# Values of attention in three blocks for every two quads, in place of four

## The edit

The blocks of two successive quads are cut anew. Their 2 x 512 query columns are put end to end and cut at 341 and 682, which gives three blocks in three of four steps: 341 columns of the first quad, 171 of the first with 170 of the second, 342 of the second. The pair of quads on a diagonal (512 and 256 columns) is cut at 384 into two blocks. The middle block has eight matmuls, four for each part. The waits on `pv_done` now count these blocks; the copy of the accumulator and the turning of its sums follow one and three steps after the unit's new last block.

```diff
--- before.py
+++ after.py
@@ -89,13 +89,32 @@
     shift_at = {step_of_entry[last_entry[u]] + 4: u for u in range(NU)}
     assert len(split_at) == len(shift_at) == NU
 
-    def values_step(q, half):
-
+    BLOCKS, block_at, last_block = [], {}, {}
+    for q in range(0, NQ, 2):
         u, jq = QUADS[q]
-        return 2 * (q + BEHIND) + (half if jq < 2 * UNITS[u][1] + 1 else 0)
-
-    copy_at = {values_step(last_quad[u], 1) + 1: u for u in range(NU)}
-    sums_at = {values_step(last_quad[u], 1) + 3: u for u in range(NU)}
+        diag = jq == 2 * UNITS[u][1]
+        cuts = (0, 384) if diag else (0, CH * 2 // 3, CH * 4 // 3)
+        ends = cuts[1:] + (CH + (HALF if diag else CH),)
+        for n, (first, end) in enumerate(zip(cuts, ends)):
+            block = []
+            if first < CH:
+                block.append((q, first, min(end, CH)))
+            if end > CH:
+                skip = HALF if diag else 0
+                block.append((q + 1, max(first - CH, 0) + skip, end - CH + skip))
+            for part in block:
+                last_block[part[0]] = len(BLOCKS)
+            block_at[2 * (q + BEHIND) + n] = len(BLOCKS)
+            BLOCKS.append(block)
+
+    block_step = {n: s for s, n in block_at.items()}
+
+    def values_step(q):
+
+        return block_step[last_block[q]]
+
+    copy_at = {values_step(last_quad[u]) + 1: u for u in range(NU)}
+    sums_at = {values_step(last_quad[u]) + 3: u for u in range(NU)}
     assert len(copy_at) == len(sums_at) == NU
 
 
@@ -123,21 +142,10 @@
 
         return CH if b < c else (t + 1) * P
 
-    def value_cols(c, jq, k, half):
-
-        first = 0 if c == 0 and jq == 0 else exp_col(c, 2 * jq + k)
-        return max(first, half * HALF), (half + 1) * HALF
-
-    def halves(q):
-
-        u, jq = QUADS[q]
-        return [1] if jq == 2 * UNITS[u][1] + 1 else [0, 1]
-
-    product_of, products = {}, 0
-    for q in range(NQ):
-        for half in halves(q):
-            products += 1
-            product_of[q, half] = products
+    def value_cols(c, jq, k, first, end):
+
+        zeroed = c == 0 and jq == 0
+        return max(first, 0 if zeroed else exp_col(c, 2 * jq + k)), end
 
 
     diagonals = {}
@@ -619,7 +627,7 @@
 
             def copy_acc(u):
 
-                act.wait_ge(pv_done, product_of[last_quad[u], 1])
+                act.wait_ge(pv_done, last_block[last_quad[u]] + 1)
                 nc.scalar.activation(acc_s[:, u % 2, :], bank(ACC_BANK), ACT.Copy).then_inc(acc_copied, 1)
 
             def copy_shift(u):
@@ -641,7 +649,7 @@
                     if s % 2 == 0 and s // 2 >= QUADS_IN_RING:
 
                         q = s // 2 - QUADS_IN_RING
-                        act.wait_ge(pv_done, product_of[q, halves(q)[-1]])
+                        act.wait_ge(pv_done, last_block[q] + 1)
                     exponentials(s, 0)
                     exponentials(s, 1)
                     if s == step_of[(NP - 1) * C]:
@@ -832,25 +840,27 @@
                               identf[:, :])
                 last.then_inc(ring_filled, 1)
 
-            def values(q, half):
-
-                u, jq = QUADS[q]
-                p, c = UNITS[u]
-                if jq == 0 and u:
-
-                    pe.wait_ge(acc_copied, u)
-                last_step = 2 * q + 1
-                pe.wait_ge(score_read, exp_slot[last_step] + 2)
-                if last_step in diagonals:
-
-                    pe.wait_ge(mask_done, diagonals[last_step])
-                for h in range(2):
-                    for k in range(2):
-                        group = 32 * (2 * h + k)
-                        first, end = value_cols(c, jq, k, half)
-                        last = mm(bank(ACC_BANK)[group:group + HD + 1, first:end], vh[:, 2 * jq + k, 2 * p + h, :],
-                                  prob[:, q % QUADS_IN_RING, h, k, first:end], start=(jq == 0 and half == 0),
-                                  stop=(jq == 2 * c + 1))
+            def values(n):
+
+                for q, start, stop in BLOCKS[n]:
+                    u, jq = QUADS[q]
+                    p, c = UNITS[u]
+                    if jq == 0 and start == 0 and u:
+
+                        pe.wait_ge(acc_copied, u)
+                    last_step = 2 * q + 1
+                    pe.wait_ge(score_read, exp_slot[last_step] + 2)
+                    if last_step in diagonals:
+
+                        pe.wait_ge(mask_done, diagonals[last_step])
+                    for h in range(2):
+                        for k in range(2):
+                            group = 32 * (2 * h + k)
+                            first, end = value_cols(c, jq, k, start, stop)
+                            if first < end:
+                                last = mm(bank(ACC_BANK)[group:group + HD + 1, first:end], vh[:, 2 * jq + k, 2 * p + h, :],
+                                          prob[:, q % QUADS_IN_RING, h, k, first:end], start=(jq == 0 and start == 0),
+                                          stop=(jq == 2 * c + 1 and stop == CH))
                 last.then_inc(pv_done, 1)
 
             pe.wait_ge(const_ready, CONSTS)
@@ -862,10 +872,8 @@
             for s in range(-PROLOGUE, NS + TAIL):
                 if s == 0:
                     pe.wait_ge(v_evacuated, 2 + 2 * C)
-                q = s // 2 - BEHIND
-                for half in halves(q) if 0 <= q < NQ else ():
-                    if values_step(q, half) == s:
-                        values(q, half)
+                if s in block_at:
+                    values(block_at[s])
                 es = list(entries_at[s])
                 scored = 0 <= s < NS
                 if scored:
```

## The computation

```python
scores = jnp.einsum('bhqd,bhkd->bhqk', q, k) * scale          # s = 4096, 16 heads of 16
causal = jnp.tril(jnp.ones((s, s), dtype=bool))
scores = jnp.where(causal[None, None], scores, jnp.float32(-100000.0))
attn = jax.nn.softmax(scores, axis=-1)
out = jnp.einsum('bhqk,bhkd->bhqd', attn, v)
...
x = x + _layernorm(_L0_attn_ref(_layernorm(x, axis=-1), ...), axis=-1)
x = x + _layernorm(_L0_ffn_ref(_layernorm(x, axis=-1), ...), axis=-1)
```

## The kernel as it stood

| | |
|---|---|
| time, median of 3 runs | 2000.46 us (1992.63 to 2002.98) |
| the profiled execution: its own time | 1983.52 us |
| its span | 1981.8 us |
| mean granted clock of TensorE | 0.965 |
| TensorE busy, share of the span | 1801.2 us, 91% |
| VectorE busy | 1563.3 us, 79% |
| ScalarE busy | 1352.1 us, 68% |
| attention, from 201 to 1724 us: TensorE, VectorE, ScalarE busy | 1471.7, 1306.8, 1196.0 of 1523 us |
| granted clock in attention | 0.97 to 1.00 |
| TensorE idle in attention: before score products (L778), for the exponential (L617) | 22.1 us, 60 times |
| before values (L851), for the accumulator's copy (L623) | 13.0 us, 57 times |
| seven row maxima of full width in one go on VectorE, from 1085.86 us | 8.42 us |
| an exponential of 512 columns in attention, mean | 597 ns |

### One profiled run, no edit

The page is one execution under the profiler, slowest core; times in us unless marked ns, Lnnn a source line. Parts: engine busy times, 40 slices in busy tenths (PEclk is TensorE's granted clock), DMA queues, the critical chain, the costliest instruction groups (busy, mean ns, idle before and its releaser), DMA issues.

```text
span 1981.8 us, 41600 instructions
## 1 busy us (share of the span) xinstructions
PE 1801.2 (91%) x16576; PEld 862.0 (43%) x16576; DVE 1563.3 (79%) x1891; ACT 1352.1 (68%) x2702; POOL 310.4 (16%) x631
## 2 busy tenths in 40 slices
PE   5930999999999999999999999999999999879997
PEld 5810333333433333334433333443333333468886
DVE  6640899998888999987899998878998676367764
ACT  3310677888777888887778888877887788634542
POOL 4200310000121000001210000112000001124533
PEclk9955999999999999999999999999999899989999
DMA  6741000010001001100010001001100200000000
GB/s 218 240 116 52 2 1 2 2 40 27 2 9 42 18 2 23 28 18 2 26 30 13 2 25 41 2 2 33 34 2 18 70 1 2 2 1 21 21 21 22
DMA packets 42119, 61.19 MB, mean 31 GB/s; under 512 B 7960, under 2 KB 23704, under 8 KB 41560
## 3 DMA queue, kind: packets, MB, share of 16 engines
q1 hardware_dynamic: 33304, 51.01, 8.5%
q10 hardware_dynamic: 8640, 7.74, 1.2%
HBM read 37.10 MB, written 20.97 MB: 29 GB/s over the span
## 4 chain that ended last, share of the span: by engine, by line
PE 76%; DVE 8%; ACT 6%; DMA 5%; SPq 3%; issue 2%; ACTq 0%; POOL 0%; DVEq 0%
PE ps L851 28%; PE ps L778 22%; PE ps L798 11%; DVE mx L1053 4%; ACT prob L617 4%; PE ps L915 3%; PE ps L933 3%; DMA qs<-shift 3%; PE ps L831 2%; DMA qk_parts<-parts 2%; PE ps L789 2%; ACT acc_s L623 2%; PE ps L718 1%; PE ps L901 1%; SPq L400 1%
## 5 line engine op out<-in xcount | busy, mean ns | idle before, releaser
L1053 DVE TENSOR_REDUCE mx<-ps 128x2 f32<-128x1024 f32 (+3 forms) x1152 | 1287.6, 1136 | 246.0 <-PE ps L798 151.5
L617 ACT ACTIVATE prob<-ps 128x512 f32<-128x512 f32 (+3 forms) x2304 | 1168.0, 561 | 376.5 <-PE ps L778 343.2
L851 PE MATMUL ps<-prob,vh 128*17 128x256 f32 x8704 | 683.3, 380 | 13.3 <-ACT acc_s L623 13.0
L778 PE MATMUL ps<-qs,ks 50*128 50x512 f32 (+3 forms) x2304 | 609.4, 477 | 71.4 <-DMA qs<-shift 49.1
L798 PE MATMUL ps<-ks,qs 48*128 48x512 f32 (+3 forms) x2304 | 497.0, 394 | 37.9 <-DVE parts L1009 30.6
L778 PEld LDWEIGHTS ps<-qs,ks 50*128 50x128 f32 x2304 | 247.8, 184 | 567.9 <-ACT prob L617 458.8
L851 PEld LDWEIGHTS ps<-prob,vh 128*17 128x17 f32 x8704 | 144.4, 95 | 320.1 <-ACT prob L617 165.5
L798 PEld LDWEIGHTS ps<-ks,qs 48*128 48x128 f32 x2304 | 241.9, 189 | 53.2 <-issue 31.0
L505 POOL TENSOR_SCALAR_AFFINE_SELECT prob<-prob 128x256 f32<-128x256 f32 x256 | 104.1, 406 | 557.8 <-ACT prob L617 556.5
L533 POOL TENSOR_TENSOR h_lo<-h_raw,h_hi 128x512 fp32r<-128x512 f32 x64 | 91.7, 1442 | 131.1 <-ACT h_hi L668 129.5
L485 POOL CAST negm_hi<-negm 128x8 fp32r<-128x8 f32 x64 | 12.1, 190 | 516.1 <-ACT prob L617 337.5
(11 more groups left out here) (97 smaller groups left out, 1095.1 us busy)
## 6 DMA issues: line engine op xcount, KB each, us to landing
qk_parts<-parts SPq DMA_DIRECT2D x32, 512.0 KB, 4.3
qs<-qk_parts SPq DMA_DIRECT2D x98, 64.0 KB
ks<-qk_parts SPq DMA_DIRECT2D x98, 64.0 KB
x<-in_L_attn_x SPq DMA_DIRECT2D x8, 512.0 KB, 5.9
qs<-shift SPq DMA_DIRECT2D x256, 2.0 KB
x_sb<-in_L_attn_x ACTq DMA_DIRECT2D x8, 512.0 KB, 7.7
out_dram<-y SPq DMA_DIRECT2D x8, 512.0 KB, 2.9
qs<-qk_parts SPq DMA_DIRECT2D x96, 32.0 KB
```

The costliest lines, as they stand in the source:

```text
L617: nc.scalar.activation(prob[:, s // 2 % QUADS_IN_RING, h, s % 2, col:CH], bank(EXP_BANK + n % EXP_BANKS)[:, col:CH], ACT.Exp).then_inc(sco ...
L778: mm(bank(EXP_BANK + n % EXP_BANKS)[:, col:CH], ks[p % 2][row:row + AUG, j * P:(j + 1) * P], qs[p % 2][row:row + AUG, c * CH + col:(c + 1) ...
L851: last = mm(bank(ACC_BANK)[group:group + HD + 1, first:end], vh[:, 2 * jq + k, 2 * p + h, :], prob[:, q % QUADS_IN_RING, h, k, first:end], ...
L1053: v.tensor_reduce(mx[:, u % 2, :, t, b], ps[:, at:at + 2, 0:cols], axis=AX.X, op=ALU.max).then_inc(ring_read, 1)
```

## On the chip

New time over old: 1.056, so slower.

The kernel takes 2103.45 us (median of three runs, 2101.2 to 2109.89) against 2000.46 us before. The ratio is 1.056 (95% interval 1.052 to 1.059), so the change is slower by 103 us. The profiled execution has a span of 2108.1 us and a mean granted clock of 0.938 (0.965 before). The spans of the two profiled executions differ by 126 us; the profiled one of before, 1983.52 us, was quicker than every other execution of that kernel on record (1985.96 us and more). One execution of a later kernel, 2089.83 us with the diagonal cut alone, was slower than its others at a lower clock and is left out of that kernel's median and ratio.

A forecast was written before the change was run, and what follows sets the result against it. The prediction took TensorE to bound the kernel, busy 1471.7 of 1523 us where the change acts. To the time before it added 96 us off-diagonal, less some 20, plus 15 diagonal: 2090 us, range 2045 to 2130.

The forecast's parts named there:

- The loop: Off-diagonal step without values: head 1's score product waits for a bank, holding the step to 1.25 us instead of 0.67.
- The price of a block: TensorE, values blocks: 0.13 us fixed each; 341 columns take 0.70 us, a step with such a block 1.37 us.
- The off-diagonal total: 224 off-diagonal pairs of quads: four steps take 5.36 us against 4.93, 0.43 us more each, 96 us in all.
- The 20 us taken off: Deduction for the end, where fewer row maxima share TensorE, and for products that overlap in the held step.
- The diagonal pairs: 64 diagonal pairs, two blocks for three, now with two steps without values: 15 us added.
- The other side: Third score bank lets TensorE run ahead; VectorE's 1.20 us row maximum bounds, four steps 4.82 us, kernel 1975 us; faster 0.07.

## Review

### Why the prediction was right, and where it was wrong

**Main cause.** The change is slower because it takes the block of values out of one step in four, and such a block had hidden a wait. TensorE's score product for head 1 needs a bank that ScalarE frees only 1.24 to 1.25 us after the step before it issued its scores; three banks serve two products a step. A step without a block has only 0.67 us of other work. TensorE's waits for the exponentials rose from 22.1 us in 60 waits to 104.4 us in 336. With the blocks of before and only the fourth step emptied the kernel took 2050.07 us against 1995.14, and with other work put into that wait the changed kernel fell from 2103.45 to 2017.68 us, in part because the clock rose with it. A second cause makes up the rest: some 42 to 48 of the 103 us came with the diagonal pairs, and there the loss is TensorE's clock, which falls to its lower level behind two steps without values in a row.

**The loop, right.** I forecast that a step without values would be held to 1.25 us between score products, read from the one such step that each unit had before. The timeline after shows 1.24 us, with 0.27 us idle; over the 168 such steps outside the last pair of a unit the median is 1.24 us. The Trainium skill, in Perfetto Trace Analysis, section Matmuls, says that independent groups of matmuls should rotate over PSUM banks so that reading one out overlaps the next group's work. The traces agree and add the limit: three banks for two products a step overlapped fully only in steps that had a block of values.

**The price of a block, right.** I took 0.13 us as fixed and 0.70 us for 341 columns; the blocks start 1.36 to 1.37 us apart as forecast, and four steps take 5.34 us where 5.36 was forecast, against 4.93. Two blocks back to back paid the price once (0.99 us for both), so the new cut was not needed to save it.

**The off-diagonal total, too large.** I multiplied 0.43 us by 224 pairs to 96 us, and took off 20 us for the end and for overlap, which leaves 76 us. With off-diagonal pairs alone in three blocks the kernel lost 61 us, and its profiled span 72 us. Paired from the timelines, the 224 pairs lost 68 us together, and not alike. The 120 pairs in the middle of a unit lost 0.41 us (median, 5.01 to 5.41 us), near the forecast. The 48 first pairs of longer units lost 0.28 us (5.76 to 6.04 us); what hides the rest there was not isolated. The 56 last pairs of a unit lost only 0.18 us (4.71 to 4.95 us). Their step without a block falls on the diagonal, where the score products and exponentials are short: head 1's product comes 0.91 us after the step before in place of 1.24. These lines of the kernel with off-diagonal pairs alone show one such step:

```profile
1113.12 0.38 PE L786 MATMUL ps<-qs,ks 50*128 50x256 f32 x2
...
1113.57 0.22 PE L786 MATMUL ps<-qs,ks 50*128 50x128 f32 x1
1114.03 0.32 PE L786 MATMUL ps<-qs,ks 50*128 50x128 f32 x1 [0.24 <-ACT prob L625]
```

One clean stretch was taken as the cost of all. The 20 us taken off happened to be near the difference, for reasons that were not these.

**The diagonal pairs, too small.** I put 15 us on two steps without values in a row. They brought 42 to 48 us (2103.45 against 2055.88 us, each measured beside another median of before), and 68 us when they were the only change. I had counted waits alone, and those hardly cost. The profiled execution of the change has attention units that are 56.5 us longer in all than those with off-diagonal pairs alone; 53.8 us of it lie in the 28 units that had a stretch at the lower clock, and 2.7 us in the 35 that had none. What cost was the clock, which the prediction did not speak of. After such a pair of steps, with waits of 0.21 and 0.49 us, TensorE's granted clock fell to its lower level (0.53 over 1086.66 to 1090.20 us), and a block took 1.34 us in place of 0.77. Shown is that the arrangement does it: with the diagonal pair's second block one step later, and the accumulator's copy with it, the granted clock over the middle of attention was 1.00 in place of 0.97; with the diagonal cut as the only change it was 0.96. The Trainium skill, in TensorE: Matmul & The Clock Gate, section A second HAM failure mode: psum-queue depth-cycling, tells of a kernel whose short idle gaps between groups of matmuls made the clock swing between its two levels. The traces agree in part: the clock swings between the two levels here too, right behind gaps of 0.21 and 0.49 us. But 65.5 us of waits in 252 pieces left the clock full, where 32.6 us in 94 pieces, with pairs of steps, did not. And with row maxima put into the waits the clock still fell behind a unit's end where TensorE was busy for 3.19 of 3.20 us (0.50 over the 3.30 us that followed). So the gaps alone are not shown to be the cause. What the low stretches share, 24 of 26 after the change and 25 of 26 with the diagonal cut alone, is that they begin 1 to 3.5 us after a copy of the accumulator, with two steps without values in a row before them.

**The total.** The two errors went opposite ways. The forecast was 96 - 20 + 15 = 91 us over the median of before; measured were 61 us and 42 to 48 us, 103 us together. The mechanism of the wait was right. That 2090 us was as near as it was is in part luck, for the split was not the forecast one, and the second part had another cause.

**The other side, refuted.** I had named as the way to a faster kernel that three banks would let TensorE run ahead, with VectorE as the bound at 4.82 us for four steps. No off-diagonal step without a block ran so: in the change's trace the shortest of the 168 outside a unit's last pair held head 1's product to 1.24 us. VectorE fell from 79% to 75% of the span.

### What to carry to other kernels

Before work is moved out of a slot of a loop that several engines share, look for what that work hides: find the same slot without it in the trace (here a unit's end) and read which wait comes up there. Fewer and larger blocks pay only where each slot still holds as much work as the longest way round a buffer; if not, fill the slot with other independent work. Here even that only came near the kernel before (2017.68 against 1995.14 us), and none of the kernels beat it. Scale a cost that was read in one stretch only after reading it at two or three other places, and look at the granted clock where several short steps will follow one another.

### What the runs showed of the hardware that was not expected

- In these runs TensorE's clock went by where the steps without a block stand, not by the sum of the waits. Moving one block per unit by one step, and the accumulator's copy with it, raised the mean granted clock from 0.938 to 0.959 with the same matmuls; the kernel with the lowest clock, 0.924, had fewer waits than most. The clock also fell where the waits had been filled with row maxima. Why two such steps in a row lower it, and only in some units, is open.
- A middle block of 16 matmuls with 171 and 170 columns held TensorE 0.70 us up to the next score products, as long as 8 matmuls with 341: the eight more weight loads cost nothing that shows. Two blocks of 256 columns back to back held it 0.99 us, where two apart take 0.56 us each.
- The loop over score banks cost nothing visible while 1.10 us lay between score products, although it needs 1.24 us, it seems because head 1's product can lag about 0.15 us behind head 0's at no cost. Where the products and exponentials are short, on a diagonal, the same loop took 0.91 us.
